# Placing the dense matmuls of a chunk in other slots of a two-recurrence kernel

**Profiler page.** The page is one execution under the profiler, slowest core; times in us unless marked ns, Lnnn a source line. Parts: engine busy times, 40 slices in busy tenths (PEclk is TensorE's granted clock), DMA queues, the critical chain, the costliest instruction groups (busy, mean ns, idle before and its releaser), DMA issues.

```text
span 3249.9 us, 226869 instructions
## 1 busy us (share of the span) xinstructions
PE 2880.3 (89%) x102314; PEld 2152.5 (66%) x102314; DVE 2582.9 (79%) x7146; ACT 1708.7 (53%) x4791; POOL 1255.9 (39%) x1542
## 2 busy tenths in 40 slices
PE   1488999999999999999999999999999999999765
PEld 1355677777676777677667777766677767767553
DVE  4668888888888888888888888888888888888864
ACT  4446655555555555555555555555555555555532
POOL 0014434443443444434434444344344443443520
PEclk9999999999999999999999999999999999999875
DMA  6400000000000000000000000000000000000000
GB/s 265 152 17 17 17 18 24 24 18 24 18 24 19 24 25 24 18 24 24 18 18 25 24 25 18 24 23 20 18 24 25 24 18 24 18 25 18 17 16 15
DMA packets 17492, 98.61 MB, mean 30 GB/s; under 512 B 1840, under 2 KB 1840, under 8 KB 14528
## 3 DMA queue, kind: packets, MB, share of 16 engines
q1 hardware_dynamic: 16448, 83.51, 6.8%
HBM read 66.73 MB, written 16.78 MB: 26 GB/s over the span
## 4 chain that ended last, share of the span: by engine, by line
PE 60%; DVE 23%; ACT 8%; issue 6%; DMA 2%; DVEq 0%; POOL 0%; POOLq 0%; SPq 0%; ACTq 0%
PE p_fig L658 15%; PE p_fig L694 9%; PE p_fig L689 7%; PE p_m L723 5%; PE p_og L709 5%; PE p_og L666 5%; PE p_og L675 4%; PE p_og L700 4%; PE p_proj L606 4%; DVE gates_turned L1000 3%; DVE o_gate_turned L1006 2%; DVE p_c_pre_g L1023 2%; DVE states_split L1036 2%; DMA stage<-pieces_dram 2%; DVE fc_hl_ig_gz L1018 2%
## 5 line engine op out<-in xcount | busy, mean ns | idle before, releaser
L362 POOL TENSOR_TENSOR conv<-conv,conv_products 128x256 f32<-128x256 f32 x960 | 695.4, 738 | 1202.8 <-DVE o_gate_sums L1009 1113.6
L491 ACT ACTIVATE p_fig<-small_params 128x384 f32<-128x384 f32 x513 | 253.6, 494 | 924.5 <-DVE gates_turned L1000 917.5
L658 PE MATMUL p_fig<-wx_lo,x_split 128*32 128x384 bf16 x8192 | 427.8, 329 | 131.3 <-ACT p_fig L491 129.6
L1000 DVE STREAM_TRANSPOSE gates_turned<-p_fig 128x384 f32<-128x384 f32 x512 | 296.9, 580 | 248.2 <-PE p_fig L694 217.0
L694 PE MATMUL p_fig<-wh_hi,states_split 128*32 128x384 bf16 x8192 | 425.5, 327 | 24.9 <-DVE states_split L1036 23.8
L689 PE MATMUL p_fig<-wh_lo,states_split 128*32 128x384 bf16 x8192 | 426.2, 327 | 5.4 <-issue 1.4
L658 PE MATMUL p_fig<-wx_hi,x_split 128*32 128x384 bf16 x8192 | 422.6, 326 | 0.0
L509 ACT ACTIVATE conv_products<-stage,small_params 128x256 f32<-128x256 f32 x960 | 420.6, 497 | 0.0
L885 DVE SCALAR_TENSOR_TENSOR p_conv<-stage,small_params,p_conv 128x256 f32<-128x256 f32 x896 | 402.8, 477 | 0.0
L658 PEld LDWEIGHTS p_fig<-wx_lo,x_split 128*32 128x32 bf16 x8192 | 172.1, 96 | 290.4 <-ACT p_fig L491 169.5
L1036 DVE TENSOR_TENSOR states_split<-stage,states_split 128x128 bf16<-128x128 f32 (+1 forms) x566 | 294.6, 520 | 59.6
(11 more groups left out here) (160 smaller groups left out, 6348.8 us busy)
## 6 DMA issues: line engine op xcount, KB each, us to landing
stage<-pieces_dram SPq DMA_DIRECT2D x15, 2048.0 KB, 8.3
x_in<-xT_dram SPq DMA_DIRECT2D x34, 512.0 KB, 3.2
x_res<-xT_dram SPq DMA_DIRECT2D x32, 512.0 KB, 3.7
out_dram<-stage SPq DMA_DIRECT2D x32, 512.0 KB, 2.9
small_params<-small_dram SPq DMA_DIRECT2D x1, 620.0 KB, 3.3
conv_products<-cond_dram SPq DMA_DIRECT2D x1, 32.0 KB, 3.2
```

Source lines behind the costliest of these rows:

```text
L362: nc.gpsimd.tensor_tensor(t, t, prod[:, (n % RING) * C:(n % RING + 1) * C], ALU.add).then_inc(conv_add, 1)
L658: mm(rows(p_a, j, 0, NA), x_stat(pn, k, sn), gates(wx, a, k, j, 0, NA), start=False, stop=False, skip_group_check=True)
L1000: nc.vector.transpose(tza[:, :], p_a[:, 0:NA]).then_inc(a_turn, 1)
```

**Old kernel.**

| | before |
|---|---|
| median of 3 runs | 3255.4 us (3255.07 to 3256.26) |
| profiled execution, its own time | 3252.0 us |
| span of its profile | 3249.9 us |
| TensorE (PE) busy | 2880.3 us, 89% |
| VectorE (DVE) busy | 2582.9 us, 79% |
| ScalarE (ACT) busy | 1708.7 us, 53% |
| GpSimd (POOL) busy | 1255.9 us, 39% |
| mean granted TensorE clock | 0.98 |
| chain that ended last | PE 60%, DVE 23%, ACT 8%, issue 6% |

**Reference program.**

```python
# layer 0: LSTM, x += hs
a = x_t @ Wx + b + prev_h @ Wh                  # i, f, o, g
next_c = f * prev_c + i * g
next_h = o * tanh(next_c)
# layer 1: convolution over time (16 taps), projections, a decaying state
conv = conv_b + sum(x_pad[:, k:k + L] * conv_w[k, 0] for k in range(16))
B_t, C_t = softplus(proj[:N]), tanh(proj[N:])   # proj = conv @ Wp + bp
state = decay * state + dt * B_t * (x @ Ws + bs)
x += (C_t * state) @ Wo + bo
# layer 2: dense 512 x 512 layer with a low-rank part for each batch
x += x + x @ (base_layer + x_a @ x_b.T)
# layer 3: gated recurrence, x += hs
gate = sigmoid(h @ Wh.T + z_t @ Wz.T + b)
h = tanh(h * leak + gate * z_t)
```

**Modification.** The dense matmuls of a chunk are placed in other slots: the projection and the low-rank product in two slots each instead of one, the output projection of layer 1 in two slots instead of one, and the matmuls of layer 2 in ten slots instead of six. The last recurrence runs nine slots behind a chunk's border and not six. VectorE's scan, its x2 and x3 tiles and its convolution taps, ScalarE's splits and products and GpSimd's low parts stand in other slots, most of them one later.

```diff
-LAG = 6
+LAG = 9
-TAPS_AT = {(1, 0): 1, (1, 1): 1, (2, 0): 2, (2, 1): 1, (3, 0): 2, (4, 0): 2, (5, 0): 1, (6, 0): 1, (7, 0): 2, (7, 1): 1,
-           (9, 0): 2, (9, 1): 1, (10, 0): 2, (10, 1): 1, (11, 0): 2, (11, 1): 1, (12, 1): 1, (13, 0): 2, (13, 1): 1,
-           (14, 0): 2, (14, 1): 1, (15, 0): 2}
-PRODS_AT = {1: 2, 2: 2, 4: 4, 5: 4, 6: 1, 7: 3, 8: 3, 9: 1, 10: 3, 11: 1, 12: 1, 13: 4, 14: 3}
+TAPS_AT = {(0, 1): 1, (1, 0): 2, (1, 1): 1, (2, 0): 1, (2, 1): 1, (3, 0): 2, (3, 1): 1, (4, 0): 2, (5, 0): 2,
+           (6, 0): 1, (7, 0): 1, (8, 0): 1, (8, 1): 1, (9, 1): 1, (10, 1): 1, (11, 0): 2, (11, 1): 1, (12, 0): 2,
+           (12, 1): 1, (13, 0): 2, (13, 1): 1, (14, 0): 1, (14, 1): 1, (15, 0): 2}
+PRODS_AT = {1: 3, 2: 2, 3: 2, 5: 3, 7: 4, 8: 4, 9: 4, 10: 1, 11: 1, 12: 1, 13: 4, 14: 3}
-L2_AT = {12: [(0, 0, 10)], 13: [(0, 10, 15), (1, 0, 5)], 14: [(1, 5, 15)], 15: [(2, 0, 10)],
-         0: [(2, 10, 15), (3, 0, 5)], 2: [(3, 5, 15)]}
+L2_AT = {12: [(0, 0, 2)], 13: [(0, 2, 4)], 14: [(0, 4, 12)], 15: [(0, 12, 15), (1, 0, 5)],
+         0: [(1, 5, 13)], 1: [(1, 13, 15)], 2: [(2, 0, 2)], 3: [(2, 2, 11)], 4: [(2, 11, 15), (3, 0, 5)], 5: [(3, 5, 15)]}
+X3_AT = {0: 0, 2: 1, 5: 2, 6: 3}
...
@@ TensorE, side_products @@
-                if s == 1 and has_z(c):
+                if s in (1, 2) and has_z(c):
...
-                if s == 7 and has_z(c):
+                if s in (8, 9) and has_z(c):
                     pe.wait_ge(scan_op, SCAN_OPS * (c - 1))
-                    for ot in range(KT):
+                    for ot in range(2 * (s - 8), 2 * (s - 7)):
...
-                if s in (9, 10) and has_mid(c):
+                if s in (10, 11) and has_mid(c):
...
-                if s == 11 and has_z(c):
+                if s in (12, 13) and has_z(c):
...
@@ VectorE, side_work @@
-                    if (s, place) == (3, MID):
+                    if (s, place) == (4, MID):
                         scan_step(c, 0)
-                    if (s, place) == (4, MID):
+                    if (s, place) == (5, MID):
                         scan_step(c, 1)
-                    if (s, place) == (5, START):
+                    if (s, place) == (6, START):
                         scan_step(c, 2)
                         scan_step(c, 3)
-                    if (s, place) == (5, MID):
+                    if (s, place) == (7, START):
                         scan_step(c, 4)
-                    if (s, place) == (6, START):
                         scan_step(c, 5)
+                    if (s, place) == (7, MID):
                         scan_step(c, 6)
-                    if (s, place) == (6, MID):
+                    if (s, place) == (8, START):
                         scan_step(c, 7)
-                    if (s, place) == (7, START):
                         scan_step(c, 8)
...
-                    if (s, place) == (12, START):
+                    if (s, place) == (14, START):
                         for n in range(V_OPS):
                             v_step(c, n)
...
-                    if s in (1, 3) and place == START:
-                        x3_tile(c, 1, 1 - p, 2 if s == 1 else 3)
+                    if s in X3_AT and place == (MID if s == 6 else START):
+                        x3_tile(c, 1, 1 - p, X3_AT[s])
```

More of the change, by code:

```diff
@@ L417, in body @@
                         conv_low(c, 1)
-                    if s in (1, 2, 4) and has_z(c, 1):
-                        z_low(c, 1, 1 - p, {1: 1, 2: 2, 4: 3}[s])
+                    if s - 1 in X3_AT and has_z(c, 1):
+                        z_low(c, 1, 1 - p, X3_AT[s - 1])
                     if s == 7 and has_mid(c):
@@ L425, in body @@
                                 win_s[0][:, :].rearrange("p (k c) -> p k c", k=KT)[:, k], win_lo)
-                    if s in (8, 9) and has_out(c):
-                        output(c, p, s, s - 8)
-                    if s == 10 and has_z(c):
+                    if s in (12, 13) and has_out(c):
+                        output(c, p, s, s - 12)
+                    if s == 11 and has_z(c):
                         pool.wait_ge(x2_hi, c - 1)
@@ L432, in body @@
                             low(x2_s[1][:, cols], x2[:, cols], x2_s[0][:, cols], x2_lo)
[L433 to L437, removed]
+                    if s in (12, 13) and has_l0(c):
+                        x_low(c + 2, 1 - p, s - 12)
             iterations(pool, body)
@@ L550, in body @@
                     recurrences(c, p, s)
[L551 to L555, removed]
+                    if s in X3_AT and has_z(c, 1):
+                        z_high(c, 1, 1 - p, X3_AT[s])
+                    if s == 3 and has_z(c):
                         act.wait_ge(proj_mm, c - 1)
@@ L560, in body @@
                         nc.scalar.activation(spe[:, :], spa[:, :], ACT.Sigmoid).then_inc(sp_exp, 1)
-                    if s == 3 and has_z(c):
+                    if s == 4 and has_z(c):
                         nc.scalar.preload_act_table_set("natural_log_exp_and_others")
@@ L570, in body @@
                                              ACT.Copy).then_inc(win_hi, 1)
-                    if s == 9 and has_z(c):
+                    if s == 10 and has_z(c):
                         act.wait_ge(x2_done, KT * (c - 1))
@@ L728, in side_products @@
             def side_products(c, s):
+                if s in (1, 2) and has_z(c):
+                    if s == 1:
+                        pe.wait_ge(conv_lo, 2 * (c - 1))
+                    ins = three(p_p[:, 0:C], lambda a, k: wps(a, k), lambda b, k: tile(conv_s[b], k),
+                                range(2 * (s - 1), 2 * s), s == 1, s == 2)
+                    if s == 2:
+                        ins.then_inc(proj_mm, 1)
+                if s in (8, 9) and has_z(c):
+                    pe.wait_ge(scan_op, SCAN_OPS * (c - 1))
+                    for ot in range(2 * (s - 8), 2 * (s - 7)):
+                        three(p_m[ot // 2][:, (ot % 2) * C:(ot % 2 + 1) * C], lambda a, k: wos(a, ot),
+                              lambda b, k: y_s[b][:, :], (0,), True, True).then_inc(wo_mm, 1)
+                if s in (10, 11) and has_mid(c):
+                    if s == 10:
+                        pe.wait_ge(win_lo, 2 * c)
+                    ins = three(p_p[:, C:2 * C], lambda a, k: wss(a, k), lambda b, k: tile(win_s[b], k),
+                                range(2 * (s - 10), 2 * (s - 9)), s == 10, s == 11)
+                    if s == 11:
+                        ins.then_inc(u_mm, 1)
+                if s in (12, 13) and has_z(c):
+                    if s == 12:
+                        pe.wait_ge(x2_lo, 2 * (c - 1))
+                    ins = three(p_p[:, 0:C], lambda a, k: lra[a][:, k * P:(k + 1) * P], lambda b, k: tile(x2_s[b], k),
+                                range(2 * (s - 12), 2 * (s - 11)), s == 12, s == 13)
+                    if s == 13:
+                        ins.then_inc(v_mm, 1)
                 if s in L2_AT:
@@ L733, in side_products @@
                             layer(c, 0 if s >= 12 else 1, ot, lo, hi)
-                if s == 1 and has_z(c):
-                    pe.wait_ge(conv_lo, 2 * (c - 1))
-                    three(p_p[:, 0:C], lambda a, k: wps(a, k), lambda b, k: tile(conv_s[b], k), range(KT),
-                          True, True).then_inc(proj_mm, 1)
-                if s == 7 and has_z(c):
-                    pe.wait_ge(scan_op, SCAN_OPS * (c - 1))
-                    for ot in range(KT):
-                        three(p_m[ot // 2][:, (ot % 2) * C:(ot % 2 + 1) * C], lambda a, k: wos(a, ot),
-                              lambda b, k: y_s[b][:, :], (0,), True, True).then_inc(wo_mm, 1)
-                if s in (9, 10) and has_mid(c):
[L744 to L749, removed]
-                if s == 11 and has_z(c):
-                    pe.wait_ge(x2_lo, 2 * (c - 1))
-                    three(p_p[:, 0:C], lambda a, k: lra[a][:, k * P:(k + 1) * P], lambda b, k: tile(x2_s[b], k),
-                          range(KT), True, True).then_inc(v_mm, 1)
             pe.wait_ge(piece_split, 6)
@@ L921, in x2_tile @@
             def x2_tile(c, p, ot):
-                dve.wait_ge(wo_mm, KT * (c - 1))
+                dve.wait_ge(wo_mm, KT * (c - 2) + 2 * (ot // 2) + 2)
                 stt(tile(x2, ot), p_m[ot // 2][:, (ot % 2) * C:(ot % 2 + 1) * C], par("bo", ot),
@@ L943, in x3_tile @@
                 dve.wait_ge(l2_mm, KT * (c - 2 - d) + ot + 1)
-                if ot == 0 and not (isinstance(c, int) and c < 4):
-                    dve.wait_ge(out_done, 2 * (c - 3))
+                if ot == 0 and not (isinstance(c, int) and c - d < 4):
+                    dve.wait_ge(out_done, 2 * (c - 3 - d))
                 stt(by_step(z3, p)[:, ot], tile(x2, ot).rearrange("p (t b) -> p t b", b=B), 2.0,
@@ L953, in side_work @@
                 if has_z(c):
-                    if (s, place) == (3, MID):
+                    if (s, place) == (4, MID):
                         scan_step(c, 0)
-                    if (s, place) == (4, MID):
```

(21 more changed lines are left out.)

**Estimate beforehand.** TensorE was taken to bound full slots, with a chain floor near 5 us elsewhere. About 1.7 us per chunk, 50 us over 30 chunks, less some 10 us for added slots, left 40 us: 3215 us, range 3172 to 3262.

**Outcome.** New time over old: 1.0068, so slower.

The kernel with the change takes 3278.4 us (3277.0 to 3279.2, four runs) beside 3255.8 us for the kernel before on the same chip: a ratio of 1.0068, 95% interval 1.005 to 1.0085. It is slower by 22.6 us.

What follows compares the result with a forecast made beforehand.

Steps and rivals of the forecast that it cites:

- The mechanism of the even layout: First recurrence: TensorE sets full slots, a chain floor near 5 us the others; moving matmuls evens them, about 1.7 us per chunk.
- the empty slots: First recurrence, slots where TensorE waits for gate bank or state: about 4.4 us per chunk could be filled.
- slot 7 by its own scan work: Slot 7 of each chunk inherits scan work and was to cost 0.5 us.
- three added slots at the end: End of the run: the larger lag adds three slots of 3.51 us each, some 10 us lost.
- The listed slots: Per chunk: slots 1, 11, 2, 12, 14, 15 and around 5 and 6 gain; slots 3 and 7 cost 0.5 us each.
- four slots: Slots 2, 12, 14 and 15 of a chunk were to give back about 0.2 us each.
- 0.5 around slots 5 and 6: VectorE's side work, spread better around the scan, was to give 0.5 us there.
- The way to end slower that was named: VectorE, 79% busy, limits evened slots; slots 3 to 9 grow 0.5 us, about 3285 us; any slowdown over 0.2% had chance 0.16.

**Why the prediction was wrong.**

The forecast was 3215 us, a gain of 40; the change cost 22.6 us. In what follows a slot is one step of the first recurrence, and a chunk is 16 slots.

**The mechanism of the even layout was right in most slots.** It was said that slots with ten or twelve dense matmuls are set by TensorE and shrink as matmuls leave, while the empty slots have room. Slot 1 fell from 5.92 to 5.49 us, slot 11 from 5.92 to 5.26 us and slot 12 from 5.70 to 5.48 us; slot 3 rose from 5.02 to 5.60 us. All of these are within 0.25 us of the forecast. With the two costs below taken away, the evened kernel runs at 0.9937 of the kernel before. That is a gain of 20 us, half of the 40 forecast.

**The main cause is two side effects of where things came to stand, and neither was in the sum.** The first is a collision of VectorE with GpSimd. The step that failed was to price slot 7 by its own scan work, at 0.5 us more; it became 1.50 us longer (5.30 to 6.80). The work behind the state of slot 7 used to be reads of PSUM, 0.47 us each. The change put the cast of y, the output of layer 1's state, there, beside two operations of GpSimd of 1.16 us each. The low half of the state took 1.28 us in place of 0.42, and the cast 1.24 us in place of 0.28: each ended 0.14 us after one of GpSimd's. With only GpSimd's two operations moved a slot later, they took 0.29 and 0.28 us, slot 7 took 4.93 us, and the ratio to the kernel before was 1.0004, where the change had 1.0068 when first measured and 1.0079 when repeated, on another chip than this run. The collision thus cost 21 to 25 us, and 29 us where the second side effect was gone as well. Why VectorE's operation ends with GpSimd's, no run shows.

**The second is a second stop of VectorE at each jump of the loop.** The step that failed was to count a changed lag as three added slots at the end, 10 us. The lag also takes VectorE's instructions out of the chunks ahead of the loop, so that the loop's first instruction is number 1596 of the stream and no longer 1605. VectorE then stopped between instructions 1600 and 1601 in each of twelve jumps, for 1.2 to 1.8 us and 17.5 us in all, and the DMA queue q14, marked as instruction, moved twelve packets more (257 and 245). The lag alone, in the old layout, brought the stop and a ratio of 1.0081; with the loop put back to 1605 by waits that are already met it was 1.0015. In the changed kernel the same shift gave 1.0026 and not 1.0068 to 1.0079. So the lag itself costs about 5 us (0 to 10), and the place of the code 14 to 22 us. A first stop of 2.2 to 3.3 us stands at each jump in all eight traces, also in those without the second. That the second hangs on the place of the loop in VectorE's stream is shown by both shifts, and the packets go with it. What VectorE waits for in either stop, and why the place matters, no run shows.

**The sum itself was loose.** The listed slots add up to a gain of 1.1 to 1.3 us per chunk (0.8 to 1.0 from slots 1 and 11, 0.8 from four slots, 0.5 around slots 5 and 6, less 0.5 and 0.5), and the forecast took 1.7. At 1.1 to 1.3 the same sum gives a gain of 23 to 29 us and not 40. Slots 5 and 6 gave more than their 0.5: slot 5, where VectorE worked 5.96 us and did not wait before the next gates, fell from 6.65 to 5.70 us. Against this the sum had no price for slots 13 and 10, which went from 5.75 to 6.24 us and from 5.28 to 5.54 us. Together these two cost 0.75 us per chunk, about 22 us in 30 chunks. For slot 13 the traces show a reason: it is a collision too. The cast of the low-rank product, moved there, took 0.80 us in place of 0.29 and ended 0.15 us behind an operation of 128x512 of GpSimd. These 0.51 us are as much as the slot grew. No run moved that operation away.

**The way to end slower that was named is for the most part not what happened.** It was said that VectorE's load would be the limit of the evened slots, with slots 3 to 9 all longer by 0.5 us and 3285 us in total. The time comes near, by accident: slots 4, 5, 8 and 9 did not grow, and seven slots longer by 0.5 us would be 105 us in 30 chunks and not the 20 that the figure of 3285 leaves for them. What grew was slot 7, by waiting on another engine, and the jump, by a second stop of 1.2 to 1.8 us that nothing in the profile ends. Only in so far was it right that in slots 7 and 13 VectorE came late to the next gates, without a wait before them.

**What stays open.** Slot 7 fell by 1.87 us when it was freed, 56 us over 30 chunks, and the kernel gained 21 to 29 us. Of this 0.46 us per chunk, 14 us, went to slot 9, where a sum of VectorE took 0.77 us in place of 0.29 beside GpSimd's moved operations. Another part may have gone to TensorE's waits without a releaser, which were 56 and 62 us with the collision and 71 and 74 us without. The split is read from single traces and was not isolated.

**What to carry to other kernels.**

When work moves between slots, list for each new place what GpSimd does at that moment, and what the moved operation reads: here a cast of 0.28 us that came to stand beside a GpSimd operation of 1.16 us took 1.24 us, while tiles that read PSUM kept their 0.47 us. This holds for the repair as well: beside the operations that were moved out of slot 7, a sum of VectorE in slot 9 took 0.77 us in place of 0.29. Read the time per slot from the trace, not only totals, compare the length of one operation between its old and its new place, and price every slot that receives work. An edit that changes the number of instructions ahead of a loop also changes the loop's place in its stream. Here that brought a second stop behind the jump (1596 or 1599 in place of 1605), and waits that are already met, put ahead of the loop, took it away, which brought 0.4% to 0.7%.

**What the runs showed of the hardware.**

- VectorE's cast of 64x256 took 0.28 us alone and, in the kernel after, 1.24 us on average beside GpSimd's 128x512 subtraction of 1.16 to 1.17 us (31 of its 32 places; each ended 0.14 to 0.15 us behind the end of the subtraction). A cast of 128x256 took 0.29 us alone and 0.80 us beside an operation of 128x512 of GpSimd, and a sum of 128x128 with both inputs in SBUF took 0.29 us alone and 0.77 us beside the two subtractions in slot 9. Tiles of 128x256 that read PSUM took 0.47 us with and without the subtraction beside them.
- At each jump back of the loop VectorE stood 2.2 to 3.3 us in all eight traces. Where the loop opened at instruction 1596 or 1599 it stood again for 1.2 to 2.2 us, between 1600 and 1601; where it opened at 1605 it did not. The four traces with such second stops, twelve in each, have 257 packets in the queue q14, and the four without have 245.
- The same kernel took 3255.8 us in one place and 3291 and 3287 us on two numbered chips. There TensorE stood 48 to 74 us without a releaser, in all kernels run; in the first measurement it was 19.8 us before and 27.4 us after.
